# Result rows of a mixture of experts are added in DRAM instead of being loaded and added on the core

## The chip, the cores and the metric

One Trainium2 chip, of which the kernel uses one core. The metric is the device time of one execution in microseconds; a kernel's time is the median of several runs. The engines are TensorE (PE; its weight loads are listed apart as PEld), VectorE (DVE), ScalarE (ACT), GpSimd (POOL) and SyncE (SP), which here only issues DMA transfers.

## The reference

The input x is 32 images of 64 channels of 16 x 16. Three blocks follow each other, each with a residual:

```python
x = x + conv_block(group_norm(x))      # a 3x3 depthwise convolution
t = tokens(x)                          # 32 * 256 = 8192 tokens of 64 channels
t = t + attention_block(ln(t))         # hashed buckets, 8 heads, then a gelu MLP of width 256
t = t + moe(ln(t))                     # 8 experts, top 2
```

The last is the one that matters here:

```python
probs = softmax(flat @ router_w.T)
topk_probs, topk_idx = top_k(probs, 2)
topk_probs = topk_probs / (sum(topk_probs) + 1e-09)
h = silu(flat @ w1[e].T) * (flat @ w3[e].T)      # width 682
y = h @ w2[e].T
out[n] = gate_1 * y[n, first choice] + gate_2 * y[n, second choice]
```

Each token has a row from its first choice and one from its second; both are weighted by their gates, and both are added to the residual t.

## The kernel before, in words

The tokens come in eight groups (NG = 8) of 1024 (GT), four images each, kept as [128 partitions, 8 rows, 64 channels]. Convolution, attention and MLP of a group run on the core; at their end VectorE writes the group's residual into its part of the tile t2_all (`centre3`, line 2761), where it stays until the end of the kernel. Then the router chooses experts, and GpSimd writes each token's normalised row twice, once for each choice, into the DRAM tensor expert_rows, sorted by expert: 16 indirect transfers of 128 rows of 520 bytes for a group (`scatter`, line 679). A row carries the 64 channels twice, its gate, and the number of the result row that it belongs to: token n for the first choice, T + n for the second (T = 8192).

The experts run over 71 tiles of 256 rows (NT = 71, t = 0 to 70), in rounds: the tiles of round r (ROUND_OF[t]) hold rows of the groups up to r, and the first 49 tiles are mixed with the work of the later groups; the last round starts at tile 49. For a tile, SyncE loads rows into xin (`load_rows`, eight slots) and an expert's weights into wbuf (`load_weights`, four slots, 608 KB). TensorE turns the rows (L1118), multiplies (`up`, L1166), ScalarE and VectorE form silu(h1) * h3 (`silus`, `gated`), TensorE multiplies again (`down`, L1182) and turns the result (L1188), and VectorE weights it with the gates (`gate_out`, L2900) into yout. GpSimd then writes yout as two indirect transfers of 128 rows of 256 bytes into the DRAM tensor expert_results (`scatter_results`, L691), which has a row for each token and choice. Rows that only pad a tile have a number beyond the tensor and are dropped. Each tile's scatters count up the semaphore y_scattered of its slot; the slot's next use waits for it.

When all results are written, the kernel ends with a loop over the eight groups: SyncE loads the first-choice rows of a group (L596) and ScalarE's queue the second-choice ones (`load_second`, L2575), 256 KB each; VectorE adds the two (L3445) and the residual from t2_all (L3449); ScalarE's queue stores the sum to the output (L2584):

```python
tt(t3[:, i % 2, :, :], res[:, i % RES_SLOTS, 0, :, :], res[:, i % RES_SLOTS, 1, :, :], ALU.add)
...
tt(t4[:, i % 4, :, :], t3[:, i % 2, :, :], t2_all[:, i, :, :], ALU.add).then_inc(t4_ready, 1)
```

The order in which each engine goes through its operations is written out as a list of calls for each engine: `scatter(3, 4, 3)` means group 3, three transfers from the fourth on; `gated(41, 2)` tile 41, third unit. Waits between engines are semaphores in the called functions.

Of the kernel before, what the change touches and what calls it, by code (L numbers as in the profile page):

```python
# [6 lines left out]
P = 128  # L7
# [28 lines left out]
RES_SLOTS = 4  # L36
# [37 lines left out]
def hybrid_block(nc, x, consts, smalls, weights, out):  # L74
    with ExitStack() as ctx:
# [10 lines left out]
        results = nc.dram_tensor("expert_results", (DUMP, C), F32).ap()  # L86
# [7 lines left out]
        def small_of(name, p=P):  # L94
# [145 lines left out]
        res = srow[:, :, :, :, :].rearrange("p g k j w -> p (g k j w)")[:, 0:RES_SLOTS * 2 * NJ * C]\  # L240
            .rearrange("p (b k j c) -> p b k j c", b=RES_SLOTS, k=2, c=C)
        t3 = sb("t3", [P, 2, NJ, C])
        t4 = hid[:, :, :, :].rearrange("p a b n -> p (a b n)").rearrange("p (i j c) -> p i j c", i=4, c=C)
# [134 lines left out]
        res_loaded = [sem(f"res_loaded{b}") for b in range(RES_SLOTS)]  # L378
        t3_sum = sem("t3_sum")
        t4_ready = sem("t4_ready")  # L380
        out_stored = [sem(f"out_stored{b}") for b in range(4)]
# [9 lines left out]
        def _(sp):  # L391
# [42 lines left out]

            load_next_x(0)
# [3 lines left out]
            load_weights(0)  # L439
            load_rows(0)  # L440
            load_rows(1)
            load_weights(1)
            load_weights(2)
            load_rows(2)
            load_rows(3)
            load_weights(3)
            load_weights(4)
            load_rows(4)
            load_rows(5)
            load_next_x(4)  # L450
            load_rows(6)
            load_rows(7)
            load_rows(8)
            load_weights(5)
            load_weights(6)
            load_weights(7)
            load_weights(8)
            load_weights(9)
            load_rows(9)
            load_weights(10)  # L460
            load_rows(10)
            load_weights(11)
            load_rows(11)
            load_rows(12)
            load_next_x(5)
            load_weights(12)
            load_rows(13)
            load_rows(14)
            load_weights(13)
            load_weights(14)  # L470
            load_weights(15)
            load_rows(15)
            load_rows(16)
            load_weights(16)
            sp.wait_ge(sched_ready, 3)
            load_rows(17)
            load_weights(17)
            load_rows(18)
            load_weights(18)
            load_weights(19)  # L480
            load_rows(19)
            load_weights(20)
            load_rows(20)
            load_rows(21)
            load_rows(22)
            load_weights(21)
            load_weights(22)
            load_rows(23)
            load_weights(23)
            load_weights(24)  # L490
            load_weights(25)
            load_rows(24)
            load_rows(25)
            load_rows(26)
            load_rows(27)
            load_rows(28)
            load_rows(29)
            load_weights(26)
            load_weights(27)
            load_weights(28)  # L500
            load_weights(29)
            load_weights(30)
            load_rows(30)
            load_weights(31)
            load_weights(32)
            load_rows(31)
            load_rows(32)
            sp.wait_ge(sched_ready, 5)
            load_rows(33)
            load_weights(33)  # L510
            load_weights(34)
            load_rows(34)
            load_rows(35)
            load_weights(35)
            load_weights(36)
            load_rows(36)
            load_rows(37)
            load_rows(38)
            load_weights(37)
            load_weights(38)  # L520
            load_rows(39)
            load_weights(39)
# [4 lines left out]
            load_rows(42)  # L527
            load_weights(42)
            load_weights(43)
            load_rows(43)  # L530
            load_weights(44)
            load_rows(44)
            load_rows(45)
            write_pads(0)
            load_rows(46)
            load_weights(45)
            write_pads(1)
            load_rows(47)
            load_weights(46)
            load_weights(47)  # L540
            write_pads(2)
            write_pads(3)
            load_rows(48)
            load_weights(48)
            write_pads(4)
# [1334 lines left out]
        def _(act):  # L1880
# [697 lines left out]
            for i in range(RES_SLOTS):  # L2578
                load_second(i)
# [993 lines left out]
```

## Time and profile before

| | |
|---|---|
| median of three runs | 675.1 us (670.53 to 676.47) |
| the profiled execution's own time | 676.35 us |
| its span, first to last instruction | 674.5 us |
| mean granted TensorE clock | 0.918 of full speed |
| busy share of the span | PE 85%, DVE 68%, ACT 56%, POOL 55% |
| moved by DMA | 77.97 MB, 116 GB/s on average |

The busy shares are averages over three stages with different limits: the groups alone up to about 213 us, groups and expert tiles together up to about 540 us, expert tiles alone up to about 655 us, and the final loop behind that.

### The profile page before, as it was taken

How to read it: one execution, taken by the hardware profiler on the slowest of the kernel's cores; microseconds unless marked ns; L12 is line 12 of the kernel's file. 1: busy time of each engine (PE TensorE's matmuls, PEld its weight loads, DVE VectorE, ACT ScalarE, POOL GpSimd, SP SyncE). 2: the span in 40 equal slices, each digit the busy share in tenths (PEclk: the TensorE clock that was granted, in tenths of full speed). 3: DMA queues.
4: the chain of work that ended last, by engine and by line, in shares of the span. 5: the costliest groups of instructions: out<-in, count | busy, mean ns of one | idle time of the engine just before them, and what ended most of it. 6: DMA issues, size and time to landing. Idle time of an engine off the chain costs nothing.

```text
span 674.5 us, 15927 instructions
## 1 busy us (share of the span) xinstructions
PE 573.9 (85%) x5415; PEld 447.2 (66%) x5415; DVE 457.4 (68%) x1213; ACT 375.6 (56%) x844; POOL 370.7 (55%) x374
## 2 busy tenths in 40 slices
PE   2377878878699898999899998999889999999940
PEld 2256566657477775888677875787667778877720
DVE  2457688688738986899768876788477455564526
ACT  1144655556467556766668666675666545565520
POOL 2223314877803877774858687527767754424440
PEclk9997695959679999999999997999999999999975
DMA  2000000011423445443613654216436965555419
GB/s 94 9 17 17 1 0 25 29 37 36 130 72 96 154 119 175 123 129 104 203 31 109 179 163 124 95 61 186 153 119 176 242 204 169 174 172 182 137 38 338
DMA packets 46625, 77.97 MB, mean 116 GB/s; under 512 B 7488, under 2 KB 30048, under 8 KB 46544
## 3 DMA queue, kind: packets, MB, share of 16 engines
q1 hardware_dynamic: 35600, 60.01, 29.6%
q0 software_dynamic: 8640, 12.74, 5.7%
q10 hardware_dynamic: 2304, 4.20, 1.7%
q8 instruction: 44, 0.72, 0.5%
q14 instruction: 37, 0.30, 0.1%
HBM read 60.90 MB, written 16.47 MB: 115 GB/s over the span
## 4 chain that ended last, share of the span: by engine, by line
PE 52%; DVE 14%; POOL 13%; issue 13%; DMA 5%; ACT 1%; SPq 0%; POOLq 0%; ACTq 0%; DVEq 0%
PE bk L1166 22%; PE bk L1182 12%; POOL expert_rows L679 5%; PE bk L1118 2%; PE bk L1067 2%; POOL rr L634 2%; POOL expert_results L691 2%; PE bk L994 2%; DMA expert_rows<-srow,pos 2%; PE bk L1188 1%; PE bk L1032 1%; PE bk L987 1%; POOL r L645 1%; DMA out<-hid 1%; DMA srow<-expert_results 1%
## 5 line engine op out<-in xcount | busy, mean ns | idle before, releaser
L1166 PE MATMUL bk<-xs,wbuf 64*128 64x256 f32 (+1 forms) x1704 | 200.5, 375 | 4.6 <-DVE units L2889 2.4
L691 POOL DMA_INDIRECT expert_results<-yout,xin x142 | 143.3, 1009 | 104.4 <-DVE yout L2900 71.6
L1166 PEld LDWEIGHTS bk<-xs,wbuf 64*128 64x128 f32 x1704 | 146.5, 188 | 34.5 <-issue 15.9
L679 POOL DMA_INDIRECT expert_rows<-srow,pos x128 | 130.1, 1016 | 47.9 <-issue 42.2
L2889 DVE TENSOR_TENSOR units<-bk,silu 128x512 f32<-128x512 f32 x142 | 95.5, 684 | 48.6 <-ACT silu L2001 44.7
L2001 ACT ACTIVATE silu<-bk 128x512 f32<-128x512 f32 x142 | 84.4, 596 | 60.2 <-PE bk L1166 58.9
L1182 PE MATMUL bk<-units,wbuf 128*64 128x128 f32 x1704 | 109.3, 279 | 2.1 <-DVE units L2893 1.9
L1182 PEld LDWEIGHTS bk<-units,wbuf 128*64 128x64 f32 x1704 | 92.9, 138 | 18.0 <-issue 16.8
L2891 DVE TENSOR_TENSOR units<-bk,silu 128x256 f32<-128x256 f32 x71 | 29.8, 420 | 35.8 <-ACT silu L2006 32.7
L1989 ACT ACTIVATE xs<-bk 128x256 f32<-128x256 f32 x71 | 27.1, 384 | 29.2 <-PE bk L1118 28.4
L2003 ACT ACTIVATE silu<-bk 128x256 f32<-128x256 f32 x71 | 27.3, 384 | 25.2 <-PE bk L1166 23.9
L634 POOL TENSOR_TENSOR rr<-vare,c_mhalf 128x16 f32<-128x16 f32 x8 | 23.4, 2928 | 30.8 <-DVE vare L2666 30.7
L1994 ACT ACTIVATE ysb<-bk 128x128 f32<-128x128 f32 x71 | 19.5, 275 | 33.7 <-PE bk L1182 32.6
L1032 PE MATMUL bk<-vblk,prob_t 128*128 128x144 f32 x256 | 37.4, 297 | 1.0 <-DVE att L2729 0.7
L1032 PEld LDWEIGHTS bk<-vblk,prob_t 128*128 128x128 f32 x256 | 34.0, 197 | 3.1 <-issue 2.0
L645 POOL TENSOR_TENSOR r<-vare,c_mhalf 128x8 f32<-128x8 f32 x8 | 13.4, 1670 | 38.7 <-DVE vare L2769 38.7
L1118 PE MATMUL bk<-const,xin 128*128 128x128 f32 x142 | 30.3, 297 | 3.1 <-DMA xin<-expert_rows 2.1
L1067 PEld LDWEIGHTS bk<-small,hid 128*128 128x128 f32 x256 | 30.2, 193 | 3.5 <-issue 2.0
L1067 PE MATMUL bk<-small,hid 128*128 128x128 f32 (+1 forms) x256 | 31.8, 278 | 0.8 <-ACT hid L1963 0.8
L994 PE MATMUL bk<-kblk,qt 64*128 64x256 f32 x128 | 30.0, 492 | 1.0 <-DVE ssub L2720 1.0
L2900 DVE TENSOR_TENSOR yout<-bk,xin 128x128 f32<-128x128 f32 x71 | 19.8, 282 | 15.9 <-PE bk L1188 15.7
L1963 ACT ACTIVATE hid<-bk,fc_bias 128x512 f32<-128x512 f32 x32 | 20.3, 684 | 16.8 <-PE bk L1057 16.7
(204 smaller groups left out, 969.3 us busy)
## 6 DMA issues: line engine op xcount, KB each, us to landing
wbuf<-in_weights SPq DMA_DIRECT2D x71, 608.0 KB
xin<-expert_rows SPq DMA_DIRECT2D x71, 130.0 KB, 2.8
expert_results<-yout,xin POOLq DMA_INDIRECT x142
xg<-in_x SPq DMA_DIRECT2D x8, 256.0 KB, 2.8
expert_rows<-srow,pos POOLq DMA_INDIRECT x128
srow<-expert_results SPq DMA_DIRECT2D x8, 256.0 KB, 5.0
srow<-expert_results ACTq DMA_DIRECT2D x8, 256.0 KB, 6.0
out<-hid ACTq DMA_DIRECT2D x8, 256.0 KB, 5.6
```

What stands on the lines that cost most here:

```text
L634: g.tensor_tensor(rr[:, :, :].rearrange("p a j -> p (a j)"), vare1[:, :, :].rearrange("p a j -> p (a j)"), c_mhalf[:, :], ALU.pow).then_in ...
L679: g.indirect_dma_start(rows[0:NE * REG, :], bass.IndirectOffsetOnAxis(ap=pos[:, d, k, j:j + 1], axis=0), srow[:, d % ROW_SLOTS, k, j, :], ...
L691: g.indirect_dma_start(results[:, :], bass.IndirectOffsetOnAxis(ap=xin[:, t % X_SLOTS, h, ROW - 1:ROW].bitcast(U32), axis=0), yout[:, t % ...
L994: return mm(bk12[:, f, par * 256:(par + 1) * 256], half_of(f, qt)[:, par, (p // 2) * P:(p // 2 + 1) * P], half_of(f, kblk)[:, m, :, :].rea ...
L1032: last = mm(bk5[:, at:at + 2 * (C + HEADS)].rearrange("p (r c) -> p r c", r=2), prob_t[:, p % 2, 2 * bp + ch, :], vblk[:, m, ch, :].unsque ...
L1067: last = mm(y_of(c)[:, j:j + n, :], hid[:, a, par, q * P:(q + 1) * P], fc2_s[:, a, :].unsqueeze(1).broadcast_to([P, n, C]), start=a == 0, ...
L1118: last = turn(xt_of(t)[:, h * P:(h + 1) * P], xin[:, t % X_SLOTS, h, 0:2 * C], ident)
L1166: last = mm(bank[:, ch * MT:ch * MT + n], wbuf[part, t % W_SLOTS, at:at + P], xs[part, t % 2, first:first + n], start=True, stop=True)
L1182: last = mm(y_bank(t)[half * C:(half + 1) * C, 0:P], wbuf[:, t % W_SLOTS, at:at + C], units[:, t % 2, q, tokens:tokens + P], start=chunk = ...
L2001: f(silu[:, q, :], h1_ps[q], ACT.Silu).then_inc(silu_ready, 1)
L2889: tt(units[:, t % 2, q, :], h3_ps[q], silu[:, q, :], ALU.mult).then_inc(unit_ready, 1)
L2891: tt(units[:, t % 2, q, 0:MT], h3_ps[q][:, 0:MT], silu[:, q, 0:MT], ALU.mult)
```

## The change

The output gets twice as many rows: rows 0 to T - 1 for the tokens, rows T to 2T - 1 for the second choices; the caller takes the first T. SyncE stores each group's residual into the first part as soon as it is there, and zeros into the second part (`store_t2`, 16 transfers of 256 KB, placed among the loads). The scatters of results write into this output and add to what lies there (`compute_op=ALU.add`): first choices onto the residual, second ones onto the zeros. They wait for the stores of all groups that their round can hold. At the end GpSimd waits for all scatters and issues eight transfers from DRAM to DRAM, which add the second part onto the first. The loop of loads, additions and stores is gone, and with it the tensor expert_results, the tiles t3 and t4, and the loads into res.

```diff
-        results = nc.dram_tensor("expert_results", (DUMP, C), F32).ap()
...
+        zero = sb("zero", [P, NJ * C])
...
+            def store_t2(c):
+                sp.wait_ge(t2_ready, c + 1)
+                if c == 0:
+                    sp.wait_ge(zero_ready, 1)
+                wait(sp, t2_stored, 32 * c)
+                sp.dma_start(out[c * GT:(c + 1) * GT, :].rearrange("(p j) c -> p (j c)", p=P),
+                             t2_all[:, c, :, :].rearrange("p j c -> p (j c)")).then_inc(t2_stored, 16)
+                sp.dma_start(out[T + c * GT:T + (c + 1) * GT, :].rearrange("(p j) c -> p (j c)", p=P),
+                             zero[:, :]).then_inc(t2_stored, 16)
...
             def scatter_results(t):
                 pool.wait_ge(yout_ready, t + 1)
+                pool.wait_ge(t2_stored, 32 * min(ROUND_OF[t] + 1, NG))
                 pool.sem_inc(waited, 1)
                 for h in range(2):
                     g.indirect_dma_start(
-                        results[:, :],
+                        out[:, :],
                         bass.IndirectOffsetOnAxis(ap=xin[:, t % X_SLOTS, h, ROW - 1:ROW].bitcast(U32), axis=0),
-                        yout[:, t % X_SLOTS, h, :], None, bounds_check=DUMP - 1, oob_is_err=False)\
+                        yout[:, t % X_SLOTS, h, :], None, bounds_check=DUMP - 1, oob_is_err=False, compute_op=ALU.add)\
                         .then_inc(y_scattered[t % X_SLOTS], 16)
...
             scatter_results(70)
 
+            for b in range(X_SLOTS):
+                pool.wait_ge(y_scattered[b], 32 * ((NT - b + X_SLOTS - 1) // X_SLOTS))
+            for c in range(NG):
+                g.dma_start(out[c * GT:(c + 1) * GT, :].rearrange("(p j) c -> p (j c)", p=P),
+                            out[T + c * GT:T + (c + 1) * GT, :].rearrange("(p j) c -> p (j c)", p=P),
+                            max_dma_last_dim=2048, accum_op=ALU.add).then_inc(summed, 16)
+            pool.wait_ge(summed, 16 * NG)
...
-                sp.dma_start(res[:, i % RES_SLOTS, 0, :, :].rearrange("p j c -> p (j c)"), res_v[i, 0])\
...
-                act.dma_start(out[i].rearrange("p j c -> p (j c)"), t4[:, i % 4, :, :].rearrange("p j c -> p (j c)"))\
...
-                tt(t4[:, i % 4, :, :], t3[:, i % 2, :, :], t2_all[:, i, :, :], ALU.add).then_inc(t4_ready, 1)
```

Besides this, the order of the calls is written anew for all five engines, over the whole kernel. Some places of SyncE's and GpSimd's lists:

```diff
             load_rows(3)
+            store_t2(0)
             load_weights(2)
+            store_t2(1)
+            load_rows(4)
...
             load_weights(8)
+            store_t2(2)
+            load_rows(9)
...
+            load_rows(43)
+            store_t2(7)
+            load_rows(44)
...
             scatter(7, 0, 5)
             scatter_results(40)
-            scatter(7, 5, 7)
+            scatter(7, 5, 3)
             scatter_results(41)
-            scatter(7, 12, 4)
+            scatter(7, 8, 8)
             scatter_results(42)
```

The other pairs of stores stand behind load_rows(18), load_rows(22), load_rows(23) and load_weights(32). The last scatter of token rows of a group stands behind this many calls of `scatter_results`, by group: before 0, 0, 4, 11, 20, 26, 36, 42; after 0, 0, 4, 14, 20, 29, 35, 42.

## Rows read from the trace of the kernel before

**Rows 1.** Three stretches: PE, PEld, DVE, ACT, POOL busy, PEclk, DMA share, GB/s.

```profile
213.00:540.00 327.00, 308.24 (x3091) 242.29 (x3089) 246.54 (x692) 210.52 (x471) 228.14 (x222) 0.98 0.46 137
540.00:654.80 114.80, 106.36 (x1180) 83.73 (x1180) 58.88 (x142) 59.91 (x160) 51.55 (x53) 0.97 0.49 153
654.80:674.50 19.70, 0.00 (x0) 0.00 (x0) 10.73 (x16) 0.00 (x0) 0.00 (x0) 0.50 0.87 319
```

**Rows 2.** The chain that ended last, its summary by line.

```profile
by line: PE bk L1166 22.4%; issue 12.9%; PE bk L1182 12.1%; POOL expert_rows L679 5.4%; PE bk L1118 2.5%; PE bk L1067 2.3%; POOL rr L634 2.2%; POOL expert_results L691 1.8%; PE bk L994 1.8%; DMA expert_rows<-srow,pos 1.6%; PE bk L1188 1.4%;
```

**Rows 3.** The end of that chain: start, duration, what.

```profile
650.11 0.30 DVE yout L2900
...
651.25 0.98 POOL expert_results L691
...
652.54 2.12 DMA expert_results<-yout,xin
...
655.69 6.35 DMA srow<-expert_results
...
663.51 6.38 DMA out<-hid
```

**Rows 4.** GpSimd before the end: start, duration, instruction, idle time before.

```profile
642.52 0.98 POOL L691 DMA_INDIRECT expert_results<-yout,xin  x1 [3.18 <-DVE yout L2900]
...
647.65 0.98 POOL L691 DMA_INDIRECT expert_results<-yout,xin  x1 [0.31 <-issue]
648.94 0.98 POOL L691 DMA_INDIRECT expert_results<-yout,xin  x1 [0.30 <-issue]
```

**Rows 5.** ScalarE DMA queue, 650 to 674.5 us: packets, MB, share.

```profile
q10 hardware_dynamic: 2304, 4.20, 46.0%
```

**Rows 6.** DMA issues of the whole span: KB each, median us to landing.

```profile
xin<-expert_rows SPq DMA_DIRECT2D x71, 130.0 KB, 2.8
...
xg<-in_x SPq DMA_DIRECT2D x8, 256.0 KB, 2.8
```

**Rows 7.** The output stores of line 2584, issue to landing.

```profile
DMA to landing us min/median/max: 2.0/5.6/6.4
```

**Rows 8.** Instructions on the results tensor: nanoseconds min/median/max.

```profile
L691 POOL DMA_INDIRECT expert_results<-yout,xin x142: 973/982/1732, 213.6 to 652.5; - x142
L596 SPq DMA_DIRECT2D srow<-expert_results x8: 319/326/432, 654.8 to 664.1; - x8
```

**Rows 9.** GpSimd by line, 213 to 540 us: busy, mean, idle.

```profile
L679 POOL DMA_INDIRECT expert_rows<-srow,pos x96 | 96.3, 1003 | 30.8 <-issue 26.6 <-DVE pos L2833 3.4 <-DVE yout L2900 0.6
L691 POOL DMA_INDIRECT expert_results<-yout,xin x90 | 92.3, 1026 | 42.5 <-issue 22.7 <-DVE yout L2900 19.7
```

**Rows 10.** What GpSimd waited for, 213 to 540 us.

```profile
POOL expert_results L691 <- DVE yout L2900: 19.7, 11, 7.3
...
POOL expert_rows L679 <- POOL x2t L663: 0.2, 1, 0.2
```

**Rows 11.** The chain at the start of the last round.

```profile
531.93 6.05 DMA expert_rows<-srow,pos
...
538.77 2.27 DMA xin<-expert_rows
```

**Rows 12.** The same place: engines, clock, DMA share, GB/s.

```profile
515.00:530.00 15.00, 14.51 (x160) 11.32 (x156) 8.63 (x26) 8.63 (x23) 11.35 (x13) 1.00 0.91 233
```

**Rows 13.** What SyncE waited for over the whole span.

```profile
SPq L3458 <- PE bk L1182: 188.2, 44, 20.0
```

**Rows 14.** GpSimd around its first scatter of results.

```profile
213.63 1.07 POOL L691 DMA_INDIRECT expert_results<-yout,xin  x1 [2.67 <-DVE yout L2900]
```

**Rows 15.** SyncE: the loads of the third and fourth tile of rows.

```profile
183.73 1.54 SPq L432 DMA_DIRECT2D xin<-expert_rows  x2
```

**Rows 16.** GpSimd over the whole span: two of its first instructions.

```profile
L605 POOL MEMSET xpad<- 128x648 f32 x1 | 0.6, 631 | 0.0
...
L613 POOL COPY diag_g<-small 64x1 f32<-64x1 f32 x1 | 0.2, 177 | 4.0 <-DMA small<-in_smalls 4.0
```

More of the change, by code:

```diff
@@ L377, in hybrid_block @@
         yout_ready = sem("yout_ready")
[L378 to L381, printed above, removed]
+        zero_ready = sem("zero_ready")
+        t2_stored = sem("t2_stored")
+        summed = sem("summed")
         x_groups = x.rearrange("b c h w -> (b c) (h w)").rearrange("(g s p) n -> g p s n", g=NG, s=2)
@@ L584, in _ @@
             load_weights(67)
-            load_rows(69)
             load_weights(68)
             load_weights(69)
+            load_rows(69)
+            load_rows(70)
             load_weights(70)
-            load_rows(70)
-            for b in range(X_SLOTS):
-                sp.wait_ge(y_scattered[b], 32 * ((NT - b + X_SLOTS - 1) // X_SLOTS))
-            res_v = results.rearrange("(k i p j) c -> i k p (j c)", k=2, i=NG, p=P)
-            for i in range(NG):
-                wait(sp, t3_sum, i - RES_SLOTS + 1)
-                sp.dma_start(res[:, i % RES_SLOTS, 0, :, :].rearrange("p j c -> p (j c)"), res_v[i, 0])\
-                    .then_inc(res_loaded[i % RES_SLOTS], 16)
         @block.gpsimd
@@ L610, in _ @@
             g.memset(done_tiles[:, :], 0.0)
+            g.memset(zero[:, :], 0.0).then_inc(zero_ready, 1)
             pool.wait_ge(consts_loaded, 16)
@@ L705, in _ @@
             unit_sum(0)
+            token_rstd(1)
+            group_rstd(2)
             residual(0)
@@ L781, in _ @@
-            scatter_results(14)
-            scatter(4, 2, 3)
-            rstd2(5)
-            scatter(4, 5, 1)
-            unit_sum(5)
-            scatter_results(15)
-            residual(5)
-            scatter(4, 6, 2)
-            scatter_results(16)
-            group_rstd(7)
-            scatter(4, 8, 4)
+            scatter(3, 11, 2)
+            scatter_results(12)
+            scatter(3, 13, 2)
+            scatter_results(13)
+            scatter(3, 15, 1)
+            scatter(4, 0, 2)
@@ new lines, in _ @@
+            unit_sum(5)
+            scatter(4, 2, 1)
+            rstd2(5)
+            token_rstd(6)
+            scatter(4, 3, 5)
+            scatter_results(14)
+            scatter(4, 8, 1)
+            scatter_results(15)
+            scatter(4, 9, 1)
+            token_sum(6)
+            residual(5)
+            scatter(4, 10, 3)
+            group_rstd(7)
+            scatter_results(16)
+            scatter_results(17)
+            scatter(4, 13, 1)
+            scatter_results(18)
+            row_destinations(5)
```

1490 lines of the change are left out of this document (724 added, 766 removed).

## The prediction

> **What bounds the kernel now.** The first view to read is the busy time by stretch [rows 1]. From 213 to 540 us, where the attention groups and the expert tiles share the core, TensorE is busy 308 of 327 us; from 540 us to 654.8 us, where only expert tiles are left, 106 of 114.8 us. In the last 19.7 us TensorE, ScalarE and GpSimd do nothing, VectorE is busy for 10.7 us, and the DMA engines for 0.87 of the time. The second view is the chain of work that ended last [rows 2]: TensorE's matmuls hold most of it, scatters of token rows (L679) 5.4% and scatters of result rows (L691) 1.8%. So the kernel has two limits: TensorE, with GpSimd cutting in at a few places, and then an end that is bound by DMA. The end of the chain [rows 3] tells the second apart: the last weighted tile is written at 650.11 us, GpSimd issues its second half at 652.54, it lands 2.12 us later at 654.66, and from there it is loads, two additions by VectorE and stores up to 674.5 us, 19.8 us in all.
>
> The profiled execution took 676.35 us with a span of 674.5; the median of the runs shown is 675.1, 1.25 lower. I make the sum against 676.35 and take 1.25 off at the end.
>
> **The end: removed and added.** Removed are sixteen loads of 256 KB, sixteen additions of VectorE and eight stores of 256 KB. Added are, behind the last scatter, a wait and eight transfers of 256 KB issued by GpSimd, each of which reads second choices, reads the rows they belong to and writes the sum. The bytes at the DRAM are the same: three passes over 2.1 MB. I count an engine's time by pass. ScalarE's queue moved 16 transfers of 256 KB in 46.0% of 16 engines over 24.5 us [rows 5], that is 180 us, or 180 / 16 / 16 = 0.70 us of each engine for one pass of one transfer. The three passes of before are 24 x 0.70 = 16.9 us of the 19.8. What an adding transfer takes of an engine no row shows. If its second read and its write hide behind the first read, eight take 5.6 us, and then GpSimd's issuing binds: 8 x 1.28 = 10.2 us with the 0.98 us and the 0.30 us behind it that its scatters show [rows 4]. If two reads go one after another and the write runs beside them, as read and write of a plain copy do in its one pass, it is 16 x 0.70 = 11.3 us. If all three follow each other, 16.9 us. I take 11.3, since it keeps to what a copy shows.
>
> Ahead of that stands the landing of the last scatter, which now has to read the old row before it writes: 2.12 us as before [rows 3] at the least, 2.12 + 2.27 = 4.4 us with a whole load from DRAM in front [rows 11]; I take 3.2. Then GpSimd's answer to the wait, 0.85 us as between the end of yout at 650.41 and the scatter at 651.25 [rows 3], the first issue 0.98, the data 11.3, and a landing of 2.12 - 0.98 = 1.14 us behind the last of it. From 652.54 that is 3.2 + 0.85 + 0.98 + 11.3 + 1.14 = 17.5, an end at 670.0 us against 674.5: **-4.5 us**. The best ends: 2.12 + 0.85 + 10.2 + 2.0 (the shortest landing of a 256 KB store [rows 7]) = 15.2, an end at 667.8, -6.7. The worst: 4.4 + 0.85 + 0.98 + 16.9 + 1.14 = 24.3, an end at 676.8, +2.3.
>
> Here a page can be weighed. A single load of 256 KB lands in 2.8 us [rows 6], the stores of the crowded end in 5.6 [rows 7]. The Trainium skill, page "DMA: Bandwidth & Descriptors", section "Anatomy of one DMA", gives transfers of the software queue 2.0 us plus the bytes at 436 GB/s; as an estimate from it, 2.6 us for 256 KB. By that the end would be bound by GpSimd's issuing, about 1.9 us less than the sum above. The single load agrees with it, the crowded store doesn't.
>
> **The scatter of results with an addition.** It occurs 142 times, 90 of them between 213 and 540 us [rows 9]. Its cost on GpSimd without the addition is 0.98 us in the median and up to 1.73 [rows 8]. A scatter of token rows, which are twice as long (520 bytes against 256), costs the same mean, 1.00 against 1.03 us [rows 9], so the price goes by the rows and not by their bytes. If adding needs nothing more from GpSimd, it is +0. If the price goes by addresses, and an adding row has three (source, old row, target) for two, it is half as much again, +0.49. I take the middle, **+0.25 us each**. What of it is on the path: the chain holds 1.8% of 674.5 us = 12 us of L691, some twelve instructions [rows 2]; 12 x 0.25 = **+3.0 us**, with ends 0 and +5.9. The other 130 hide in GpSimd's waits: in the shared stage it waits 51.0 us for others (nine rows, of which the first and the last are shown [rows 10]) against 90 x 0.25 = 22.5 us of added work.
>
> Again a rule of the skill speaks, against the change: "DMA: Bandwidth & Descriptors", section "SWDGE vs HWDGE vs iDMA", says that accumulating goes through GpSimd's queue only, where software writes one descriptor for the source and one for the target of each operation. If the old row needs a third, the estimate is the upper end, and the sum would be 2.9 us longer. Rows of this case show only the plain form.
>
> **Stores in the middle.** Sixteen transfers of 256 KB are new on SyncE's queue: the residual of each group, and zeros. SyncE's own cost is about 0.33 us each [rows 8], 5 us in all, and it waits 188 us for TensorE alone [rows 13], so that is hidden; uncovered it would be 5 us. Each pair waits for the residual of its group and for the pair before. Behind it on the queue stand loads of rows and weights, and TensorE waits for those; but the residual is ready before its group's rows are scattered, and the loads behind it of the same round need those rows anyway. The first two pairs stand behind the loads of the fourth tile's rows, which are issued by 185.3 us [rows 15], 28 us ahead of the first scatter of results at 213.63 us [rows 14], and two landings of 2.8 us [rows 6] fit in. So the new wait of the scatters for the stores is met, and costs nothing; the waits that GpSimd passes now leave no more than the same 0.30 us gap [rows 4]. The zeros themselves are one memset like that of L605, 0.6 us, and GpSimd waits 4.0 us for the small weights right behind it [rows 16].
>
> Bytes cost where the DMA engines are full: from 515 to 530 us they are busy 0.91 of the time [rows 12], and there the chain waits 6.05 us for token rows to land and 2.27 us for their load [rows 11]. The last pair of stores comes near it, 2 x 0.70 = 1.4 us of engine time at most; I take **+0.5 us**, ends 0 and 1.4. The reads of the adding scatters are 32 KB each and go beside a share of about 0.5 elsewhere [rows 1].
>
> **The new order.** All five instruction orders are laid out anew. But for the stores they hold the same operations. By group, the last scatter of token rows stands behind the same number of result scatters in groups 0 to 2, 4 and 7, behind 14 instead of 11 in group 3, 29 instead of 26 in group 5 and 35 instead of 36 in group 6. Three pairs are 3 x 2 x 1.28 = 7.7 us of GpSimd, and the tiles of the round before run meanwhile. No row prices this. I take 0 and -5 to +5 us, half of what the chain loses at the start of the last round, from the scatter at 531.93 to the end of the load at 541.04 [rows 11].
>
> **Sum.** -4.5 + 3.0 + 0.5 + 0 = -1.0: 676.35 - 1.0 - 1.25 = **674.1 us**, no change that shows: 1%, 6.75 us, is about what a measurement here tells from none.
>
> **Rivals.** (a) *The end does not get shorter*, so the change doesn't do what it says: the same three passes go through the same engines, now from one queue. For it speaks that the end is DMA at 0.87. +2.3 + 3.0 + 0.5: 680.9 us. (b) *GpSimd becomes the bound of the shared stage.* An adding scatter costs 0.75 us more, the distance of the longest plain one, 1.73 us, from the median [rows 8]. 90 x 0.75 = 67.5 us against 51.0 us of waits leaves +16.5; it decides from 51.0 / 90 = 0.57 us. At the end six scatters stand back to back from 642.52 to 649.92 [rows 4], with a pause of 1.34 before the last two: 8 x 0.75 - 1.34 = +4.7. With -4.5 and +0.5 the time is 692.3 us. Against it: price goes by rows, and the rows are as many. (c) *The adding transfers don't overlap*, each being a load and then a store: 2.8 [rows 6] + 2.0 [rows 7] = 4.8, eight of them 38.4 for 11.3 us: 701.2 us, slower. Against it: plain transfers overlap freely. (d) *All at its best*: end -6.7, free additions, an order better by 5: 676.35 - 11.7 - 1.25 = 663.4 us, faster.
>
> **Chances.** My forecast 0.45, (a) 0.12, (b) 0.13, (c) 0.12, (d) 0.18. (a) is within 1%; of the forecast's own cases some 0.09 lie above +1% with additions at +0.49 and a bad order. So faster 0.18, within 1% 0.48, slower 0.34. The range takes in (a), (b) and most of (d) and leaves (c) out: 664.5 to 694.
>
> **What would show it.** The end: last scatter to end of span 17.5 us, now 22.0; eight issues at 1.28 us or waits between them. The additions: the mean of L691's successor near 1.25 us, GpSimd's waits for yout shrunk. The stores: no wait of GpSimd for them. Wrong I would be through a scatter over 1.55 us on GpSimd, through adding transfers that land one by one, or through TensorE waiting for loads behind a store on SyncE's queue.

## The result and the profile after

The change makes the kernel slower: 701.8 us in the median (699.25 to 706.38) against 675.4, a ratio of 1.041, 95% interval 1.034 to 1.047. The forecast was 674.1 us, and the time lies above the range too. The profiled execution took 699.25 us with a span of 697.3, against 676.35 and 674.5.

**Where the 22.8 us of span lie.** Four points can be found in both traces, so the span is cut there. ("The last round's rows" is the load of rows with which the chain enters the last round; the other points come from the end of the chain.)

| point | before, us | after, us | lost up to here |
|---|---|---|---|
| the last round's rows are loaded (xin) | 541.04 [rows 11] | 555.77 | +14.7 |
| the last yout is written | 650.41 [rows 3] | 668.30 | +17.9 |
| the last scatter of results has landed | 654.66 [rows 3] | 676.81 | +22.15 |
| end of the span | 674.5 | 697.3 | +22.8 |

So two thirds are lost before the last round begins, 3.2 us in the last round, 4.3 us between the last yout and the last landing, and the end proper, which was to give back time, is 0.65 us longer. Of the 3.2 us, 2.4 are TensorE's own: it is busy 108.75 of 112.53 us (555.77 to 668.30) against 106.36 of 109.37 us (541.04 to 650.41), at a granted clock of 0.97 for 0.99, nearly all of it at the higher of its two levels. That the change lowers this clock no run shows. The first view to read after is the one by stretch again, with the columns of [rows 1]:

```profile
213.00:540.00 327.00, 299.09 (x2922) 233.21 (x2922) 238.66 (x670) 200.38 (x449) 260.41 (x207) 0.97 0.55 135
540.00:654.80 114.80, 109.45 (x1181) 87.41 (x1181) 57.57 (x135) 59.57 (x160) 79.53 (x55) 0.97 0.72 176
654.80:697.30 42.50, 10.83 (x122) 7.93 (x118) 6.67 (x18) 5.82 (x16) 23.65 (x19) 0.69 0.38 60
```

In the shared stage TensorE, VectorE and ScalarE all do less than before in the same 327 us, GpSimd alone does more: 260.4 us against 228.1. VectorE's instructions themselves did not get longer, 0.356 us on average in both kernels (238.66 / 670 and 246.54 / 692); there are fewer of them. The granted clock is 0.97 for 0.98. The chain that ended last, by line (after line 695 is the scatter of results, 682 that of token rows, 887 the final transfers):

```profile
by line: PE bk L1182 14.4%; issue 11.6%; POOL out L695 9.4%; POOL expert_rows L682 9.3%; PE bk L1198 8.5%; PE bk L1134 1.7%; PE bk L1048 1.2%; DMA expert_rows<-srow,pos 1.1%; PE bk L1083 1.1%; PE bk L1204 1.0%; POOL out L887 1.0%; PE bk L10
```

The two kinds of scatter held 1.8% and 5.4% of the chain in [rows 2]; now they hold 9.4% and 9.3%, and a matmul line that held 22.4% holds 14.4%. The scatter itself, by source line (nanoseconds min/median/max) and by DMA issue to landing:

```profile
L695 POOL DMA_INDIRECT out<-yout,xin x142: 1533/1547/2042, 203.8 to 674.1; - x142
...
DMA to landing us min/median/max: 2.9/3.3/6.3
```

Against 973/982/1732 in [rows 8], the adding scatter holds GpSimd 0.57 us longer; by the means of the page, 1572 ns, 142 of them take 223.2 us. What GpSimd still waits for between 213 and 540 us (total, times, longest), after the pauses named "issue" that lie between any two of its DMAs:

```profile
POOL out L695 <- DVE yout L2893: 11.5, 5, 5.3
POOL expert_rows L682 <- DVE pos L2826: 3.9, 2, 3.6
POOL r L643 <- DVE vare L2743: 2.4, 1, 2.4
POOL rr L637 <- DVE vare L2659: 0.9, 1, 0.9
```

Together with three rows of 0.2 to 0.3 us that is 19.5 us, where [rows 10] summed to 51.0. Into the last round the chain runs through GpSimd: destinations of the last group's rows are ready at 518.96 us, and its last scatter of token rows starts at 547.35, after

```profile
547.35 5.34 DMA expert_rows<-srow,pos
...
553.48 2.29 DMA xin<-expert_rows
```

28.4 us from destinations to last scatter, where before it was 25.4 us (506.5 to 531.93). The destinations themselves are 12.5 us later than before, so most of the 14.7 us had built up in the groups ahead of the last. GpSimd at the end (start, duration, instruction, idle time before):

```profile
657.43 1.55 POOL L695 DMA_INDIRECT out<-yout,xin  x1 [1.32 <-DVE yout L2893]
...
668.55 1.55 POOL L695 DMA_INDIRECT out<-yout,xin  x1 [0.30 <-DVE yout L2893]
670.40 1.55 POOL L695 DMA_INDIRECT out<-yout,xin  x1 [0.30 <-issue]
672.25 1.55 POOL L695 DMA_INDIRECT out<-yout,xin  x1 [0.30 <-issue]
674.10 1.55 POOL L695 DMA_INDIRECT out<-yout,xin  x1 [0.30 <-issue]
677.54 6.86 POOL L887 DMA_DIRECT2D out<-out  x8 [1.89 <-DMA out<-yout,xin]
```

Ten scatters stand back to back, 1.85 us apart, so that four are still to be issued when the last yout is written at 668.30; in [rows 4] GpSimd had to pause for yout before the last two. Behind that come the transfers that add, and then nothing (stretches, last two columns DMA share and GB/s; then the software queue from 677 us to the end):

```profile
676.80:679.00 2.20, 0.00 (x0) 0.00 (x0) 0.00 (x0) 0.00 (x0) 1.46 (x3) 0.50 0.00 0
679.00:691.00 12.00, 0.00 (x0) 0.00 (x0) 0.00 (x0) 0.00 (x0) 5.40 (x7) 0.50 1.03 174
691.00:692.00 1.00, 0.00 (x0) 0.00 (x0) 0.00 (x0) 0.00 (x0) 0.00 (x0) 0.50 0.08 14
692.00:697.30 5.30, 0.00 (x0) 0.00 (x0) 0.00 (x0) 0.00 (x0) 0.00 (x0) 0.50 0.00 0
```

```profile
q0 software_dynamic: 1152, 2.10, 61.3%
```

The data move for 12 us, and in the last 5.3 us of the span no engine and no DMA does anything that the profile shows.

### The profile page after: what moved, and what is told of

It reads as the page before. It is cut to its first block, busy times and chain, and to the rows that moved or that the text cites. A ratio compares the mean times of both kernels' runs of the same rounds, so it can differ in the third digit from the quotient of the medians.

```text
span 697.3 us, 15905 instructions
## 1 busy us (share of the span) xinstructions
PE 575.7 (83%) x5415; PEld 447.3 (64%) x5415; DVE 450.2 (65%) x1197; ACT 373.7 (54%) x844; POOL 459.2 (66%) x383
## 4 chain that ended last, share of the span: by engine, by line
PE 33%; POOL 23%; issue 12%; DVE 2%; DMA 2%; ACT 1%; POOLq 0%; SPq 0%; DVEq 0%; ACTq 0%
PE bk L1182 14%; POOL out L695 9%; POOL expert_rows L682 9%; PE bk L1198 9%; PE bk L1134 2%; PE bk L1048 1%; DMA expert_rows<-srow,pos 1%; PE bk L1083 1%; PE bk L1204 1%; POOL out L887 1%; PE bk L1010 1%; POOL r L648 1%; PE bk L1073 1%; DMA xin<-expert_rows 1%; PE bk L1101 1%
## 5 line engine op out<-in xcount | busy, mean ns | idle before, releaser
L695 POOL DMA_INDIRECT out<-yout,xin x142 | 223.2, 1572 | 75.9 <-DVE yout L2893 39.0
L1182 PE MATMUL bk<-xs,wbuf 64*128 64x256 f32 (+1 forms) x1704 | 202.6, 378 | 9.9 <-DVE units L2882 4.6
L1182 PEld LDWEIGHTS bk<-xs,wbuf 64*128 64x128 f32 x1704 | 148.1, 190 | 41.2 <-issue 18.7
L1198 PE MATMUL bk<-units,wbuf 128*64 128x128 f32 x1704 | 112.0, 283 | 5.1 <-DVE units L2886 3.7
L1198 PEld LDWEIGHTS bk<-units,wbuf 128*64 128x64 f32 x1704 | 95.3, 141 | 23.7 <-issue 19.6
L637 POOL TENSOR_TENSOR rr<-vare,c_mhalf 128x16 f32<-128x16 f32 x8 | 23.4, 2920 | 25.4 <-DVE vare L2659 25.4
L2009 ACT ACTIVATE ysb<-bk 128x128 f32<-128x128 f32 x71 | 19.5, 275 | 33.7 <-PE bk L1198 32.9
L1048 PE MATMUL bk<-vblk,prob_t 128*128 128x144 f32 x256 | 35.8, 290 | 0.4 <-ACT prob_t L1962 0.2
L1048 PEld LDWEIGHTS bk<-vblk,prob_t 128*128 128x128 f32 x256 | 32.6, 190 | 1.6 <-ACT prob_t L1962 0.9
L2893 DVE TENSOR_TENSOR yout<-bk,xin 128x128 f32<-128x128 f32 x71 | 19.7, 283 | 21.0 <-PE bk L1204 19.5
L626 POOL TENSOR_TENSOR grstd<-gvar,c_mhalf 128x2 f32<-128x2 f32 x8 | 7.0, 878 | 39.8 <-DVE gneg L2634 39.8
L1134 PEld LDWEIGHTS bk<-const,xin 128*128 128x128 f32 x142 | 15.6, 142 | 23.6 <-issue 14.5
L1010 PE MATMUL bk<-kblk,qt 64*128 64x256 f32 x128 | 28.4, 440 | 1.9 <-DVE ssub L2713 1.2
```

The costliest lines, as they stand in the source:

```text
L695: g.indirect_dma_start(out[:, :], bass.IndirectOffsetOnAxis(ap=xin[:, t % X_SLOTS, h, ROW - 1:ROW].bitcast(U32), axis=0), yout[:, t % X_SL ...
L1010: return mm(bk12[:, f, par * 256:(par + 1) * 256], half_of(f, qt)[:, par, (p // 2) * P:(p // 2 + 1) * P], half_of(f, kblk)[:, m, :, :].rea ...
L1048: last = mm(bk5[:, at:at + 2 * (C + HEADS)].rearrange("p (r c) -> p r c", r=2), prob_t[:, p % 2, 2 * bp + ch, :], vblk[:, m, ch, :].unsque ...
L1134: last = turn(xt_of(t)[:, h * P:(h + 1) * P], xin[:, t % X_SLOTS, h, 0:2 * C], ident)
L1182: last = mm(bank[:, ch * MT:ch * MT + n], wbuf[part, t % W_SLOTS, at:at + P], xs[part, t % 2, first:first + n], start=True, stop=True)
L1198: last = mm(y_bank(t)[half * C:(half + 1) * C, 0:P], wbuf[:, t % W_SLOTS, at:at + C], units[:, t % 2, q, tokens:tokens + P], start=chunk = ...
```

## The experiments

Three theories at first. **Theory 1**, GpSimd: the adding scatter takes GpSimd's time, and GpSimd sets when rows and results arrive. **Theory 2**: the new order. **Theory 3**: the stores in the middle, or the adding at the end. A fourth, the DMA traffic of the additions themselves, is put against the first in runs 3 and 9. All ratios are against runs of the kernel before on the same chip.

**1. The change with plain scatters.**

```diff
-                        ..., oob_is_err=False, compute_op=ALU.add)\
+                        ..., oob_is_err=False)\
```

> The changed kernel whole, but its 142 scatters of results write plainly instead of adding (left out: the residual and the zeros are overwritten). Theory 1, the price on GpSimd: an adding scatter takes 1.55 us there against 0.98, and that makes the shared stage 14.7 us longer and the end of GpSimd's queue 4.3 us longer. Then 18 to 22 us come back: 680 to 684 us. Theory 2, the new order: nothing comes back in the shared stage, 697 us or more. Theory 3, the stores in the middle or the adding at the end: 697 us or more too.

684.92 us, ratio 1.013 (1.009 to 1.017), 1 us above the range of theory 1. The addition in the scatter alone is worth 2.8 of the change's 4.1%; new order, stores and end hold the remaining 1.3%. In this run's trace the last round's rows are loaded at 546.59 us, 9.2 us earlier than in the change.

**2. The addition alone, in the kernel before.** Result rows are added onto zeros that sixteen early stores have written; everything else is before's.

```diff
+            for i in range(2 * NG):
+                sp.dma_start(zero_v[i], zero).then_inc(zeroed, 16)
...
+                pool.wait_ge(zeroed, 32 * NG)
...
-                        ..., oob_is_err=False)\
+                        ..., oob_is_err=False, compute_op=ALU.add)\
```

> The kernel before, its order and its end, but the scatters of results add onto a results tensor that sixteen early stores have zeroed. Theory 1: 15 to 20 us longer than before, 690 to 696 us, with 1.55 us for an adding scatter. Theories 2 and 3: within 1% of before, 669 to 682 us.

701.03 us, ratio 1.037 (1.033 to 1.041): with before's order and before's end, nearly the whole loss. That is 5 us above the range of theory 1, and more than the 2.8% of run 1: in before's order an addition seems to cost more than in the new one, though the intervals don't settle it. The row that it rests on is the scatter's, nanoseconds min/median/max:

```profile
L700 POOL DMA_INDIRECT expert_results<-yout,xin x142: 1537/1554/2297, 211.7 to 676.8; - x142
```

**3. GpSimd's time alone.** Plain scatters in the kernel before, and behind each a memset of 0.74 us.

```diff
+                    wait(pool, filled, 2 * t + h)
+                    g.memset(filler[:, :], 0.0).then_inc(filled, 1)
```

> The kernel before with plain scatters, and behind each of the 142 scatters of results a memset that nobody reads, of about 0.7 us on GpSimd, so that a scatter and its memset take together what an adding scatter takes (0.57 us more). If GpSimd's time alone makes the loss: 692 to 702 us, as with adding scatters in the order of before (701.0). If the loss comes from the adding's reads and landings in the DMA engines: 676 to 684 us.

699.79 us, ratio 1.030 (1.024 to 1.035). GpSimd's timeline shows why 0.74 us is the right size: the memset takes up the pause too, so that the step from scatter to scatter is 1.87 us, for 1.85 in the change and 1.29 before.

```profile
674.82 0.98 POOL L693 DMA_INDIRECT expert_results<-yout,xin  x1 [0.17 <-issue]
675.78 0.74 POOL L699 MEMSET filler<- 128x728 f32 x1
676.68 0.98 POOL L693 DMA_INDIRECT expert_results<-yout,xin  x1 [0.17 <-issue]
```

The profiled executions of this run and the last agree point by point: rows of the last round loaded at 560.56 and 560.43 us (their loads are shown below, this run's first), last yout at 671.26 and 671.03, last scatter at 676.68 and 676.77, span 698.8 and 699.7. No reads of old rows, no adding, and yet the loss is there. The DMA share of its shared stage is even lower than before's, 0.42 for 0.46 (the column before the last):

```profile
213.00:540.00 327.00, 294.42 (x2892) 231.62 (x2893) 246.15 (x664) 198.89 (x443) 268.08 (x286) 0.97 0.42 124
```

```profile
558.30 2.26 DMA xin<-expert_rows
```

```profile
558.24 2.19 DMA xin<-expert_rows
```

That settles the main cause in favour of GpSimd's time. The filler isn't quite an addition's equal: it makes some of VectorE's instructions longer, 0.371 us on average in this stage (246.15 us for 664) for 0.364 in run 2 (242.35 for 666), which is 4 us or so of VectorE's time and small beside the 19.5 us by which the rows come later than before. The intervals of the two runs overlap, so the 0.8% between the ratios is not settled; it may be chance or the DMA side of the additions.

**4. What GpSimd's price goes by.** The change in before's order, with scatters of 64 rows instead of 128, first plain and then adding (the other 64 rows are left out).

```diff
-                        ...xin[:, t % X_SLOTS, h, ROW - 1:ROW]...
-                        yout[:, t % X_SLOTS, h, :], ...
+                        ...xin[0:C, t % X_SLOTS, h, ROW - 1:ROW]...
+                        yout[0:C, t % X_SLOTS, h, :], ...
```

> The change in the order of before, but each scatter of results takes 64 of its 128 rows and writes plainly (left out: half of the result rows, and the addition). It measures GpSimd's price of a plain scatter by rows: 0.98 us for 128. If the price is by rows alone it is about 0.5 us; if it is fixed, 0.98.

> The same with 64 adding rows (left out: half of the result rows). 1.55 us for 128. If the addition costs by row, the 0.57 us become about 0.28 above the plain scatter of 64 rows; if it costs once for each instruction, 0.57 stay.

One profiled run each, 685.61 and 696.22 us. The scatters (nanoseconds), plain and adding:

```profile
L697 POOL DMA_INDIRECT out<-yout,xin x142: 901/907/1655, 211.1 to 657.6; - x142
```

```profile
L697 POOL DMA_INDIRECT out<-yout,xin x142: 1399/1410/2165, 213.6 to 668.2; - x142
```

Half the rows save only 0.07 of 0.98 us plain and 0.14 of 1.55 us adding. The addition costs 0.50 us at 64 rows and 0.57 at 128; a straight line through both puts some 0.43 us on the instruction and 1 ns on each row. So the price of an addition is not one more address for each row. The pair says a second thing: 0.50 us more on each scatter is worth 10.6 us of kernel, though it stays below the 0.57 us from which rival (b) was to decide. With one run each the size is rough, since runs of one kernel differ by several us; but the traces put the loss in the same place, with the last round's rows loaded at 541.50 us plain and 553.09 us adding.

**5. The order alone**, the change's five lists around before's operations, with the stores' waits left in their places:

```diff
-            load_rows(6)
-            load_rows(7)
-            load_rows(8)
...
+            load_weights(3)
+            load_weights(4)
...
+            sp.wait_ge(t2_ready, c + 1)
```

> The kernel before with all five instruction orders of the changed one; in place of the stores SyncE only waits for the residual. Theory 1: within 1% of before, 669 to 682 us. Theory 2: 690 us or more. Theory 3: within 1% of before.

680.12 us, ratio 1.0065 (1.002 to 1.011). And **the change in the old order**, with the pairs of stores behind before's loads:

> The whole change, but in the instruction orders of before; the pairs of stores stand behind the loads of the rows 3, 8, 17, 25, 33, 41 and 45 and of the weights 3. Theory 1: about as slow as the change, 694 to 706 us. Theory 2: near before, 672 to 682 us. Theory 3: as slow as the change.

702.22 us, ratio 1.041 (1.037 to 1.046), the change's own. The order costs little by itself and nothing that shows where GpSimd is the bound.

**6. The new end alone** (result rows scattered plainly, the residual left out) and **the stores alone** (into a spare tensor):

```diff
+                sp.dma_start(kept[c * GT:(c + 1) * GT, :]..., t2_all[:, c, :, :]...).then_inc(t2_stored, 16)
+                sp.dma_start(kept[T + c * GT:T + (c + 1) * GT, :]..., zero[:, :]).then_inc(t2_stored, 16)
...
+                pool.wait_ge(t2_stored, 32 * min(ROUND_OF[t] + 1, NG))
```

> The kernel before with only the new end: plain scatters into the first and second part of the output, and eight adding transfers at the end (left out: the residual). The three-pass theory of the end (rival a): two reads and a write take what loads, additions and stores took, 674 to 681 us. The theory that an adding transfer takes two passes of an engine: 4 us shorter than before, 670 to 673 us. A third theory, from the traces so far: behind the last data, 5 to 9 us pass before the span ends, so that the end is as long as before or longer: 677 to 682 us.

> The kernel before plus the sixteen stores of residual and zeros into a tensor that nobody reads, and the scatters' wait for them. The theory that stores and waits are hidden: within 0.5% of before, 673 to 679 us. The theory that they hold up loads on SyncE's queue: 682 us or more.

681.08 us, ratio 1.005 (1.003 to 1.008), and 680.62 us, ratio 1.004 (1.001 to 1.007). Order, stores and end add up to 1.55%, against the 1.3% of run 1: each is small, and none gives time back. In the run with the new end alone the data are over by 671.0 us and the span ends at 679.4.

**7. Is it the adding that makes the end long?** The eight final transfers copy instead of adding.

```diff
-                            max_dma_last_dim=2048, accum_op=ALU.add).then_inc(summed, 16)
+                            max_dma_last_dim=2048).then_inc(summed, 16)
```

> The changed kernel, but its eight transfers at the end copy the second part over the first instead of adding (left out: the sum). If adding takes two passes of an engine and a copy one, the data at the end take about 5.6 us instead of 11.5 and the kernel is 4 to 6 us shorter than the change, 695 to 698 us. If the way from DRAM to DRAM is what takes the time, it stays at 700 to 703 us. In both cases the time between the last data and the end of the span tells whether that belongs to adding.

694.96 us, ratio 1.024 (1.019 to 1.029) for the change's 1.041. In the traces the end, from the first of the eight transfers to the end of the span, takes 15.1 us (679.50 to 694.6) against 19.8 (677.54 to 697.3), so adding is worth 4.7 us there. Eight copies are issued at 0.52 us each, for the change's 0.86, and land in 4.5 us instead of 7.7. But between the last data and the end of the span there is the same gap as in the change, 5.6 us:

```profile
688.00:689.00 1.00, 0.00 (x0) 0.00 (x0) 0.00 (x0) 0.00 (x0) 0.00 (x0) 0.50 0.09 37
689.00:694.60 5.60, 0.00 (x0) 0.00 (x0) 0.00 (x0) 0.00 (x0) 0.00 (x0) 0.50 0.00 0
```

**8. Where the gap behind the data comes from.** A marker (a memset of 0.1 us behind GpSimd's last wait), SyncE or ScalarE waiting in GpSimd's place, no final transfers at all, and a late plain copy of GpSimd's in the kernel before:

```diff
             pool.wait_ge(summed, 16 * NG)
+            g.memset(zero[:, 0:1], 0.0)
```

> The changed kernel, with one small memset on GpSimd behind its last wait, the one for the eight adding transfers. If the 5 to 9 us behind the last data are the landing of the adding transfers, the memset stands at the very end of the span, some 5 us behind the data. If they belong to the end of the program, the memset stands within 1.5 us of the last data and the span goes on behind it.

702.98 us in one run. The marker ran at 695.78 us, less than a microsecond behind the last data (they end between 695.0 and 695.5), and the span ended at 701.0: the wait releases at once, and the 5 us lie behind it.

```diff
-            pool.wait_ge(summed, 16 * NG)
+            sp.wait_ge(summed, 16 * NG)
```

> The change, but SyncE instead of GpSimd waits for the final transfers. In the change about 5 us lie between the last data of the final transfers and the end of the span, and a marker behind GpSimd's last wait ended 5 us ahead of it. If these are what GpSimd needs to come to its end after its wait, they run beside the transfers now: 695 to 698 us, and the span ends within 3 us of the last data. If they belong to the transfers or to any last wait, nothing changes: 700 to 703 us.

> The change with ScalarE instead of GpSimd waiting for the final transfers. If a late transfer of GpSimd's queue draws the end out, 4 to 6 us still lie between the last data and the end of the span, and the time is that of the change within 0.5%. If the end is short because ScalarE ends last, as before, the gap shrinks to about 1 us: 694 to 698 us.

698.74 us, ratio 1.031 (1.024 to 1.038), and 700.54 us, ratio 1.038 (1.027 to 1.049). SyncE's time lies between the two ranges expected of it; both intervals overlap the change's, and the gap is still there, 4 to 5 us with either. Of SyncE's and of ScalarE's run this is the last stretch of the span; the data end in the microsecond ahead of it:

```profile
692.00:696.00 4.00, 0.00 (x0) 0.00 (x0) 0.00 (x0) 0.00 (x0) 0.00 (x0) 0.50 0.00 0
```

```profile
693.00:697.00 4.00, 0.00 (x0) 0.00 (x0) 0.00 (x0) 0.00 (x0) 0.00 (x0) 0.50 0.00 0
```

> The change without its eight final transfers and without the wait for them: the first and second choices stay unadded, so the output leaves out the sum. If GpSimd's own end of program takes about 5 us, the span trails the landing of the last scatter by about 5 us here too: span about 680 to 683 us. If those 5 us belong to the adding transfers, the span ends within 2 us of the last landing: 676 to 678 us.

One run of 686.01 us, span 684.2. The last scatter starts at 674.06 and its data end by 677; then there is nothing for 7.2 us. So the gap does not belong to the final transfers.

```profile
677.00:684.20 7.20, 0.00 (x0) 0.00 (x0) 0.00 (x0) 0.00 (x0) 0.00 (x0) 0.50 0.00 0
```

```diff
+            pool.wait_ge(t4_ready, 6)
+            g.dma_start(kept[:, :], late_row[:, :]).then_inc(late, 16)
...
+            act.wait_ge(late, 16)
             for b in range(4):
                 act.wait_ge(out_stored[b], 16 * (NG // 4))
```

> The kernel before, and GpSimd issues one plain copy of 32 KB into a spare tensor when the sixth of the eight final sums is ready; ScalarE waits for it ahead of its last waits for the stores, so that ScalarE still ends last. Without final transfers the change still ended about 7 us behind the landing of its last scatter, and with SyncE waiting in place of GpSimd the gap stayed at 5 us. If a late transfer of GpSimd's queue is what draws the end of the program out, the span here ends 4 to 7 us behind the landing of the copy or later: 2 to 5 us longer than before, 0.3 to 0.8%. If it is the engine that waits last (anything but ScalarE), the span ends with the last store, as before: within 1 us of it.

681.12 us, ratio 1.006 (1.002 to 1.011). The copy is issued at 665.96 us and lands 3.8 us later at 669.76, before the last output store's data end at 671.0; ScalarE is still the last to wait. Yet the span ends 4.8 us behind the last data, 6.0 behind the copy's landing. In before, whose last transfer of GpSimd lands at 654.66 [rows 3], data move until 674 us (DMA share 0.57 from 673 to 674) and the span ends at 674.5.

```profile
665.96 0.60 POOL L882 DMA_DIRECT2D kept<-late_row  x1 [15.15 <-DVE hid L3458]
```

```profile
670.00:671.00 1.00, 0.00 (x0) 0.00 (x0) 0.00 (x0) 0.00 (x0) 0.00 (x0) 0.50 0.68 262
671.00:675.80 4.80, 0.00 (x0) 0.00 (x0) 0.00 (x0) 0.00 (x0) 0.00 (x0) 0.50 0.00 0
```

The first reading, that GpSimd needs 5 us after its last wait, falls with the runs in which others wait. What stands in all of them is late work of GpSimd's: a transfer of its queue, and with it its own last instruction, which no run parts from the transfer. The length of the gap varies: 4 to 5 us where SyncE or ScalarE waits last, 5 to 6 in the change, 7 without final transfers, and over 8 where the scatters are plain and the final transfers add (run 1 and the new end alone). What the program does in those microseconds no row shows, and it stays open.

**9. Relief for GpSimd.** VectorE adds attention and tokens in one addition for each group, and GpSimd's two operations for the residual go. First in the kernel before, then in the change with before's order, then with the end waited for by SyncE.

```diff
-            unit_sum(0)
-            residual(0)
...
+                dve.wait_ge(tok_used, b + 1)
+                tt(x2t..., u_tok[:, b % 2, :, :]..., x2..., ALU.add).then_inc(x2t_ready, 1)
```

> The kernel before with GpSimd relieved: its two additions of 128x512 for a group (unit_sum and residual, 16 in all, 21.7 us) are replaced by one on VectorE (8 of about 0.69 us, 5.5 us), which adds the token sum onto the sum that VectorE has made anyway. If GpSimd's time is what sets the shared stage, the loss of 22 us for 81 us more of it turns around: 4 to 8 us shorter than before, 668 to 673 us. If the shared stage belongs to TensorE and VectorE, 676 to 682 us.

> The change in the old order, with the two operations by which GpSimd formed the residual (per tile position) replaced by one addition of VectorE. In the kernel before the same edit gave back 1.0% (668.65 us). If GpSimd is the bound of the shared stage in the change, its relief comes back in full: the two operations fill about 48 us of GpSimd between 213 and 540 us in the kernel before, and the loss there was about 15 to 18 us, so 680 to 690 us, far more than the 7 us that the same edit is worth before. If the loss has another cause (the DMA traffic of the additions), the edit is worth the same 7 us here: 694 to 697 us.

> The relieved change of the run above with the end waited for by SyncE. If both act and add up: the time of the relieved change less 4 to 6 us, 675 to 686 us. If the wait's engine means nothing: the same as the relieved change within 0.5%.

668.65 us, ratio 0.990 (0.986 to 0.994), a kernel faster than both; 690.62 us, ratio 1.022 (1.014 to 1.029); 690.45 us, ratio 1.021 (1.015 to 1.027), where SyncE's wait again brings nothing that shows. The second result lies between the two ranges expected, just above that of GpSimd as the bound. The 48 us that this expectation names are wrong: the two operations take 10.3 us of GpSimd between 213 and 540 us before, and 13.0 in the change in before's order. Against those the result reads plainly: the rows of the last round are loaded 10.0 us earlier in the change (552.04 for 562.00, the two lines below), and the ratio falls from 1.041 to 1.022, 1.9%; in before they are loaded 6.4 us earlier (534.65 for 541.04), 1.0%. The DMA traffic of the additions is the same in both versions of the change. So GpSimd is what the change's shared stage waits for; and it was already a part of what before waits for.

```profile
549.75 2.29 DMA xin<-expert_rows
```

```profile
559.82 2.18 DMA xin<-expert_rows
```

## Why the prediction was wrong

**The step that failed** is the term for the scatter of results with an addition: +0.25 us each for twelve of them, +3.0 us in all, while the other 130 hide in GpSimd's waits. It fails twice.

*Its price.* It is +0.57 us, above the upper bound of 0.49. The bound took the price to go by addresses, because token rows twice as long cost the same. That shows only that bytes don't count; a run with half the rows (4) shows that rows hardly do either. The nearest row that showed something was the longest plain scatter, 1.73 us, which I gave to rival (b). A third address for each row would give +0.49 at 128 rows and half of that at 64; measured are 0.57 and 0.50. The Trainium skill, "DMA: Bandwidth & Descriptors", section "SWDGE vs HWDGE vs iDMA", has one source and one target descriptor for each operation; a third one for the old row, as the prediction estimated from it, does not fit these two figures either.

*Its cover.* I set the added work, 22.5 us, against 51.0 us of GpSimd's waits in the shared stage and called it hidden. Waits are no store that work can be put into anywhere. In the change, 85 scatters up to the last load of rows add 85 x 0.57 = 48 us; some 31 us of it went into waits (51.0 to 19.5), and the last round still starts 14.7 us later, 9.2 us of it through the addition by the trace of run 1. With 10.3 us less of GpSimd's work the kernel before loads the last round's rows 6.4 us earlier. Where chain and waits stand beside each other, the scatters of a group's token rows queue behind result scatters on one engine, and what those take there is on the path although GpSimd waits elsewhere. The chain's summary was read as if 1.8% said how much a longer L691 could cost. It said how much of it was on the path before it got longer.

**Rival (b)** named the right mechanism, GpSimd as the bound of the shared stage, at a chance of 0.13 and with a time of 692.3 us. Its price, 0.75, was too high, and its point of decision, 0.57 = 51.0 / 90, too late, since it took all waits as cover: at +0.50 the loss is already 10.6 us in one pair of runs (4). Its backlog at the end, +4.7, is measured at +3.7: from the last yout to the last scatter's issue it takes 5.8 us (668.30 to 674.10) against 2.1 (650.41 to 652.54); the 4.3 of the table includes a landing that is 0.6 us longer.

**The end**: -4.5 forecast, +1.2 measured from the last scatter's issue to the end of the span (23.2 us against 22.0); the backlog comes ahead of that. By terms: landing 2.71 (forecast 3.2), GpSimd's answer 677.54 - 676.81 = 0.73 (0.85), and eight issues at 0.86 us instead of the 1.28 taken as a bound. The data took 61.3% of 16 engines in 20.3 us, 12.4 us of each, 1.56 us for a transfer or 2.2 passes of 0.70, where two were forecast: data were over by about 691.5, against 677.54 + 0.98 + 11.3 = 689.8 by the forecast's terms. So two passes were nearly right. What no term held is the gap of 5 to 6 us behind the last data, and this is the second step that failed: the sum let the span end with the last landing. In before the gap does not show, and run 8 ties it to late work of GpSimd's. Without it the end would have been 4 to 5 us shorter than before's.

An adding transfer of 256 KB lands in 7.7 us in the median, a copy in 4.5 (7), and the data go on for some 7 us behind the last issue at 684.4, so the issuing does not bind the end. By the Trainium skill, "DMA: Bandwidth & Descriptors", section "Anatomy of one DMA" (2.0 us and the bytes at 436 GB/s), an estimated 2.6 us for each, it was to be bound by it.

**Rival (a)**, that the end doesn't get shorter, is true in its outcome, for another reason than the one given. **Rival (c)** is excluded: eight landings of 7.7 us in the median fit into the 14 us from 677.54 to 691.5, with the DMA engines at 1.03 busy from 679 to 691, so the transfers overlap.

**The stores in the middle**: +0.5 forecast, 0 to 1.4; measured +0.4% (0.1 to 0.7%, about 0.7 to 4.4 us). Small as forecast; the middle, 2.5 us, is above the upper end, and the interval reaches below it. Where the difference comes from stays open. **The order**: 0, -5 to +5; measured +0.65% (0.2 to 1.1%), 4.4 us in the middle, inside.

**Signs named ahead.** "A scatter over 1.55 us on GpSimd" was the first of the ways to be wrong: the median stands at it, 1.547, and the mean is over it, 1.57. "GpSimd's waits for yout shrunk" came true and was no sign of health: 19.7 to 11.5 us, with the rest of the waits gone too.

## What to carry to other kernels

Before a scatter on GpSimd gets an operation more, time one such scatter, since its price lay mostly in the instruction here and hardly in its rows. Don't net added work against an engine's summed waits: ask what stands behind it in that engine's queue, and try the sum with a filler of the same length in the old kernel, which here gave 3.0% for the 3.7% that the addition costs in that order. Late work of GpSimd's cost 4 to 9 us behind the last data here, and the kernel before, whose last transfers go through the other queues, ends within 1 us of them; so let the last work go through those.

## What the runs showed of the hardware

- An indirect scatter holds GpSimd 0.91 us for 64 rows and 0.98 for 128 plain, 1.41 and 1.55 adding: between these two sizes, nearly all of it is paid once for each instruction.
- Final transfers of 256 KB within DRAM: adding 2.2 times the 0.70 us that a plain pass of the same bytes takes of each engine, 0.86 us of GpSimd for each instead of 0.52 for a copy.
- With a late transfer of GpSimd's queue, 4 to 9 us at the end of the span show nothing in the profile, whichever engine waits last (from data that end between 691.0 and 692.5 to spans of 696.0 to 697.3; in run 1 from 675.5 to 684.2; in the kernel before with a late copy, from 671.0 to 675.8).
- Moving two additions from GpSimd to VectorE makes the kernel before 1.0% faster (668.65 us): with GpSimd 55% busy, its work was on the path.
